# Layer norm on ScalarE, routing operands in PSUM and a new step order in a two-layer attention and expert kernel

## The diff under test

The normalisation moves from VectorE to ScalarE, as x times rstd plus a shift that GpSimd computes (minus mean times rstd). The routing's operands `th`, `th_out`, `wgt`, `wgt_rest` lie in the PSUM bank in which `gate` left the logits, so `gate`'s bank comes free with `wgt_ready`. Two small copies on VectorE become memsets on the tile of the maxima, and the sum of the two values a reduction. All four lists of steps are written anew. The matmuls stay the same but for `keep_warm`, 38 in place of 35.

```diff
 # GpSimd, root
                 link(pool.tensor_scalar(veps[b][:], mv[b][:, :, 1], EPS, None, ALU.add))
-                pool.tensor_tensor(rstd[b][:], veps[b][:], mhalf[:], ALU.pow).then_inc(rstd_ready[b], 1)
+                pool.tensor_scalar(shift[b][:], mv[b][:, :, 0], -1.0, None, ALU.mult)
+                link(pool.tensor_tensor(rstd[b][:], veps[b][:], mhalf[:], ALU.pow))
+                pool.tensor_tensor(shift[b][:], shift[b][:], rstd[b][:], ALU.mult).then_inc(rstd_ready[b], 1)
 # VectorE
-            def normalise(s, b):
-                dve.wait_ge(rstd_ready[b], s + 1)
-                for q in range(QT):
-                    dve.scalar_tensor_tensor(xn[b][:, q, :], xs[b][:, q, :], mv[b][:, q, 0:1],
-                                             rstd[b][:, q:q + 1].broadcast_to([P, D]), ALU.subtract,
-                                             ALU.mult).then_inc(xn_ready[b], 1)
 # ScalarE
+            def normalise(s, b):
+                act.wait_ge(rstd_ready[b], s + 1)
+                for q in range(QT):
+                    act.activation(xn[b][:, q, :], xs[b][:, q, :], ACT.Identity, bias=shift[b][:, q:q + 1],
+                                   scale=rstd[b][:, q:q + 1]).then_inc(xn_ready[b], 1)
-            def gate_tanh(b):
+            def gate_tanh(b, bank):
...
-                act.activation(th[:], lg[:], ACT.Tanh, scale=0.5).then_inc(gate_th, 1)
+                act.activation(ps[:, bank, QT * E0:2 * QT * E0].rearrange("p (q e) -> p q e", q=QT), lg[:], ACT.Tanh,
+                               scale=0.5).then_inc(gate_th, 1)
 # VectorE, route
+                th, th_out, wgt, wgt_rest = (ps[:, bank, i * QT * E0:(i + 1) * QT * E0].rearrange("p (q e) -> p q e", q=QT)
+                                             for i in range(1, 5))
...
-                mark(dve.scalar_tensor_tensor(vsum[:], top8[:, :, 0], 2.0, top8[:, :, 1], ALU.add, ALU.add))
-                link(dve.tensor_copy(top2[:, :, 0:2], top8[:, :, 0:2]))
-                mark(dve.reciprocal(vrec[:], vsum[:]))
+                link(dve.memset(top8[:, :, 2:8], 2.0))
+                mark(dve.tensor_reduce(vsum[:], top8[:, :, 0:3], AX.X, ALU.add))
                 for q in range(QT):
-                    mark(dve.match_replace(th_out[:, q, :], top2[:, q, :], th[:, q, :], -9.0))
+                    mark(dve.match_replace(th_out[:, q, :], top8[:, q, :], th[:, q, :], -9.0))
                 settle()
+                link(dve.reciprocal(vrec[:], vsum[:]))
...
-                mark(dve.scalar_tensor_tensor(wgt[:], th[:], 1.0, pick[:], ALU.add, ALU.mult))
+                mark(dve.scalar_tensor_tensor(wgt, th, 1.0, pick[:], ALU.add, ALU.mult))
 # VectorE, choose_end
-                link(dve.tensor_copy(m1[:, 0:1], m8[:, 0:1]))
-                link(dve.match_replace(work, m1[:], work, -1.0))
+                link(dve.memset(m8[:, 1:8], 9.0))
+                link(dve.match_replace(work, m8[:], work, -1.0))
 # TensorE, gate
-                claim([bank], gate_lg, b + 1)
+                claim([bank], wgt_ready, b + 1)
 # VectorE, order: the slot choice of half 0
-                (score_max, 1, 2, 0), (choose_start, 0, 6), (choose_round, 0, 0), (choose_round, 0, 1),
-                (score_max, 1, 3, 0), (choose_round, 0, 2), (choose_round, 0, 3), (choose_round, 0, 4),
...
+                (gate_up0, 33, 4), (router_scores, 0), (gate_up0, 34, 3), (choose_start, 0, 2), (choose_round, 0, 0),
+                (gate_up0, 35, 6), (choose_round, 0, 1), (choose_round, 0, 2), (residual, 1, 2, 5), (stats, 2, 2),
...
 # TensorE, order: batch 3 of the first attention, and the second one's batches 2 and 3
-                (less_max, 0, 2, 0), (scores_T, 0, 3, 4), (less_max, 0, 3, 4), (turn_att, 0, 1, 2),
...
+                (turn_x, 2, 0, 1), (down0, 1, 4, 6), (down0, 1, 5, 6), (down0, 1, 6, 6), (project_q, 1, 0, 1),
+                (down0, 1, 7, 6), (down0, 1, 8, 6), (scores, 1, 0, 0), (scores_T, 0, 3, 4), (less_max, 0, 3, 4),
...
+                (down0, 3, 7, 7), (down0, 3, 8, 7), (turn_x, 2, 2, 6), (keep_warm, 1, 5), (project_q, 1, 2, 7),
+                (keep_warm, 2, 6), (scores, 1, 2, 0), (keep_warm, 2, 7), (turn_x, 2, 3, 7), (keep_warm, 1, 6),
```

More of the change, by code:

```diff
@@ L117, in build @@
         rstd = [sb(f"rstd{b}", [P, QT]) for b in range(B)]
+        shift = [sb(f"shift{b}", [P, QT]) for b in range(B)]
         mhalf = sb("mhalf", [P, QT])
@@ L393, in _ @@
             for step, *at in (
[L394 to L403, removed]
@@ L404, in _ @@
-                (weigh0, 3, 6), (weigh0, 3, 7), (residual_base, 2, 2), (residual_base, 2, 3), (root, 2, 3),
+                (clear,), (fill, 0), (tau_heads,), (root, 0, 0), (fill, 1), (root, 0, 1), (fill_ones,), (root, 0, 2),
+                (residual_base, 0, 3), (residual_base, 0, 0), (residual_base, 0, 1), (residual_base, 0, 2),
+                (root, 0, 3), (k_block, 1), (root, 1, 0), (residual_base, 1, 0), (root, 1, 1), (residual_base, 1, 1),
+                (weigh0, 0, 0), (root, 1, 2), (weigh0, 0, 1), (weigh0, 0, 2), (weigh0, 0, 3), (residual_base, 1, 2),
@@ new lines, in _ @@
+                (weigh0, 0, 4), (weigh0, 0, 5), (weigh0, 0, 6), (weigh0, 0, 7), (weigh0, 1, 0), (weigh0, 1, 1),
+                (weigh0, 1, 2), (root, 2, 0), (weigh0, 1, 3), (weigh0, 1, 4), (weigh0, 1, 5), (weigh0, 1, 6),
+                (weigh0, 1, 7), (residual_base, 2, 0), (residual_base, 2, 1), (root, 2, 1), (weigh0, 2, 0),
+                (weigh0, 2, 1), (root, 3, 0), (root, 1, 3), (residual_base, 1, 3), (weigh0, 2, 2), (root, 3, 1),
+                (weigh0, 2, 3), (weigh0, 2, 4), (weigh0, 2, 5), (weigh0, 2, 6), (weigh0, 2, 7), (weigh0, 3, 0),
@@ L405, in _ @@
+                (weigh0, 3, 1), (weigh0, 3, 2), (weigh0, 3, 3), (weigh0, 3, 4), (weigh0, 3, 5), (weigh0, 3, 6),
+                (weigh0, 3, 7), (residual_base, 2, 2), (root, 2, 2), (residual_base, 2, 3), (root, 2, 3),
                 (gate_onehot, 0, 0), (gate_onehot, 0, 1), (root, 3, 2), (root, 3, 3), (gate_onehot, 1, 0),
@@ L557, in _ @@
[L557 to L561, removed]
@@ L592, in _ @@
-                (gelu, 1, 6, 6, 4), (gelu, 1, 7, 7, 5), (gatedT_copy, 1, 0, 4), (gatedT_copy, 1, 1, 3),
-                (gatedT_copy, 1, 2, 6), (gatedT_copy, 1, 3, 7), (gatedT_copy, 1, 4, 6),
+                (narrow_constants,), (ctx_twice,), (delta_copy, 6), (normalise, 0, 0), (head_delta,),
+                (xnT_copy, 0, 0, 7), (k_copy, 1, 3), (q_copy, 0, 0, 7), (rows_copy, 6), (normalise, 0, 1),
+                (normalise, 0, 2), (xnT_copy, 0, 1, 7), (xnT_copy, 0, 2, 6), (q_copy, 0, 1, 7), (q_copy, 0, 2, 6),
@@ new lines, in _ @@
+                (nmT_copy, 0, 0, 7), (normalise, 0, 3), (exp, 0, 0, 0, 4), (nmT_copy, 0, 1, 3), (exp, 0, 0, 1, 5),
+                (exp, 0, 0, 2, 6), (exp, 0, 0, 3, 7), (exp, 0, 1, 0, 0), (exp, 0, 1, 1, 1), (exp, 0, 1, 2, 2),
+                (exp, 0, 1, 3, 3), (att_u_copy, 0, 0, 1), (att_u_copy, 0, 1, 3), (nmT_copy, 0, 2, 7),
+                (xnT_copy, 0, 3, 2), (attT_copy, 0, 0, 7), (attT_copy, 0, 1, 5), (q_copy, 0, 3, 6),
+                (exp, 0, 2, 0, 0), (exp, 0, 2, 1, 1), (exp, 0, 2, 2, 2), (exp, 0, 2, 3, 3), (normalise, 1, 0),
@@ new lines, in _ @@
+                (att_u_copy, 0, 2, 3), (xnT_copy, 1, 0, 2), (tanh0, 0, 5), (gate_tanh, 0, 6), (tanh0, 1, 4),
+                (normalise, 1, 1), (tanh0, 2, 7), (attT_copy, 0, 2, 3), (tanh0, 3, 2), (wgtT_copy, 0, 5),
+                (tanh0, 4, 6), (spread_copy, 0, 0, 5), (xnT_copy, 1, 1, 7), (spread_copy, 0, 1, 1),
+                (spread_copy, 0, 2, 3), (spread_copy, 0, 3, 0), (spread_copy, 0, 4, 5), (gate_tanh, 1, 7),
+                (tanh0, 5, 5), (normalise, 1, 2), (tanh0, 6, 3), (spread_copy, 0, 5, 1), (xnT_copy, 1, 2, 6),
@@ new lines, in _ @@
+                (tanh0, 7, 2), (wgtT_copy, 1, 6), (tanh0, 8, 7), (tanh0, 9, 5), (tanh0, 10, 3), (tanh0, 11, 6),
+                (tanh0, 12, 7), (tanh0, 13, 5), (tanh0, 14, 7), (tanh0, 15, 6), (tanh0, 16, 5),
+                (spread_copy, 0, 6, 6), (spread_copy, 0, 7, 3), (tanh0, 17, 7), (spread_copy, 1, 0, 2),
+                (spread_copy, 1, 1, 1), (spread_copy, 1, 2, 5), (spread_copy, 1, 3, 6), (spread_copy, 1, 4, 0),
+                (spread_copy, 1, 5, 3), (spread_copy, 1, 6, 2), (gate_tanh, 2, 5), (normalise, 2, 0),
@@ new lines, in _ @@
+                (spread_copy, 1, 7, 7), (tanh0, 18, 3), (tanh0, 19, 2), (xnT_copy, 2, 0, 1), (nmT_copy, 0, 3, 4),
+                (q_copy, 1, 0, 1), (normalise, 2, 1), (exp, 0, 3, 0, 4), (exp, 0, 3, 1, 5), (nmT_copy, 1, 0, 2),
+                (wgtT_copy, 2, 4), (xnT_copy, 2, 1, 3), (exp, 0, 3, 2, 6), (tanh0, 20, 5), (q_copy, 1, 1, 4),
+                (exp, 0, 3, 3, 7), (spread_copy, 2, 0, 6), (exp, 1, 0, 0, 0), (exp, 1, 0, 1, 1), (exp, 1, 0, 2, 2),
+                (exp, 1, 0, 3, 3), (att_u_copy, 0, 3, 1), (att_u_copy, 1, 0, 3), (spread_copy, 2, 1, 2),
@@ new lines, in _ @@
+                (nmT_copy, 1, 1, 7), (exp, 1, 1, 0, 0), (exp, 1, 1, 1, 1), (attT_copy, 0, 3, 7), (exp, 1, 1, 2, 2),
```

(108 more changed lines are left out.)

150 lines of the change are left out of this document (9 added, 141 removed).

## The computation

```python
x = x + attention0(layernorm(x), ctx, tau, delta)     # 16 heads of 8, 64 keys
x = x + ffn0(layernorm(x))                            # hands back its input too
x = x + attention1(layernorm(x), ctx, tau, delta)
x = x + ffn1(layernorm(x))

def ffn0(x):                                          # 16 experts of 64, top 2 per token
    g = sigmoid(x @ gate_w + gate_b)
    v, i = top_k(g, 2);  v = v / v.sum(-1)
    # a dense evaluation of all experts is weighted by v at i, 0 elsewhere
    return x + shared_mlp(x) + sum_e weight_e * (silu(x @ wg_e) * (x @ wu_e)) @ wd_e

def ffn1(x):                                          # 8 experts of 512, each picks 65 tokens
    s = softmax(x @ router_w.T)
    gate, idx = top_k(s.T, 65)                        # per batch and expert
    y = gelu(x[idx] @ w1 + b1) @ w2 + b2
    return zeros.at[idx].add(y * gate)
```

## The kernel as it stood

| | |
|---|---|
| median of 2 runs | 205.18 us (205.13 to 205.24) |
| profiled execution | 203.51 us; its span in the trace 201.7 us |
| TensorE busy | 182.1 us (90%) |
| TensorE weight loads | 146.1 us (72%), beside the matmuls |
| VectorE busy | 136.1 us (67%), 403 instructions |
| ScalarE busy | 97.4 us (48%), 254 instructions |
| GpSimd busy | 61.1 us (30%), 102 instructions |
| chain that ended last | TensorE 51%, VectorE 36%, issue 6%, GpSimd 3%, ScalarE 2% |
| granted TensorE clock | full in all 40 slices |

### Its profile

One profiled execution on the slowest core, in us unless ns is written; L12 is line 12 of the kernel. 1 busy time (PEld: TensorE's weight loads), 2 busy tenths in 40 slices (PEclk: granted clock), 3 DMA queues, 4 the chain that ended last, 5 costly groups with the idle time before them and its releaser, 6 DMA issues.

```text
span 201.7 us, 4342 instructions
## 1 busy us (share of the span) xinstructions
PE 182.1 (90%) x1567; PEld 146.1 (72%) x1567; DVE 136.1 (67%) x403; ACT 97.4 (48%) x254; POOL 61.1 (30%) x102
## 2 busy tenths in 40 slices
PE   8978999999897969999999998857999689999985
PEld 2555667687685857786887975525889679999975
DVE  4789475399999887972589859989436997022131
ACT  4543543864463712339526422552669454544630
POOL 5496000320368657000465930004510007200000
PEclk9999999999999999999999999999999999999999
DMA  5999100000000000000000000000000000001001
GB/s 165 356 444 429 45 5 0 3 2 0 0 5 0 2 0 3 0 3 0 2 3 0 0 0 5 3 0 0 0 3 0 0 0 5 13 13 29 1 5 52
DMA packets 3479, 8.04 MB, mean 40 GB/s; under 512 B 513, under 2 KB 2689, under 8 KB 3202
## 3 DMA queue, kind: packets, MB, share of 16 engines
q1 hardware_dynamic: 3024, 7.37, 9.6%
q10 hardware_dynamic: 434, 0.39, 0.6%
HBM read 7.24 MB, written 0.52 MB: 38 GB/s over the span
## 4 chain that ended last, share of the span: by engine, by line
PE 51%; DVE 36%; issue 6%; POOL 3%; ACT 2%; POOLq 0%; DVEq 0%; ACTq 0%
PE ps L1074 6%; PE ps L1157 5%; PE ps L1168 5%; PE ps L1188 5%; DVE nm L684 4%; DVE rows L790 4%; PE ps L897 3%; DVE m L789 3%; DVE sg L748 3%; DVE hid L749 3%; DVE xn L658 3%; PE ps L1133 3%; PE ps L1096 3%; PE ps L961 3%; PE ps L985 3%
## 5 line engine op out<-in xcount | busy, mean ns | idle before, releaser
L391 POOL TENSOR_TENSOR hid<-hid,wb_sb 128x256 f32<-128x256 f32 x32 | 22.5, 729 | 24.7 <-ACT wb_sb L517 24.6
L546 ACT ACTIVATE wg_sb<-ps,cols_sb 128x130 f32<-128x130 f32 x64 | 17.8, 380 | 12.8 <-PE ps L1168 9.5
L474 ACT ACTIVATE probs<-ps 128x512 f32<-128x512 f32 x32 | 16.8, 609 | 11.8 <-PE ps L996 11.8
L1074 PE MATMUL ps<-xnT,wg_sb 128*128 128x256 f32 x72 | 21.8, 388 | 0.3 <-DVE xs L705 0.3
L510 ACT ACTIVATE sg<-ps 128x256 f32<-128x256 f32 (+1 forms) x36 | 13.7, 385 | 16.7 <-PE ps L1074 16.3
L684 DVE TENSOR_REDUCE nm<-ps 128x16 f32<-128x1024 f32 x16 | 18.8, 1218 | 4.3 <-PE ps L964 4.2
L381 POOL TENSOR_TENSOR hid<-hid,score 128x1040 f32<-128x1040 f32 x4 | 8.6, 2159 | 39.3 <-DVE hid L816 39.3
L1074 PE MATMUL ps<-xnT,wu_sb 128*128 128x256 f32 x64 | 19.0, 379 | 0.0
L748 DVE SCALAR_TENSOR_TENSOR sg<-sg,ps 128x256 f32<-128x256 f32 x32 | 13.3, 414 | 7.5 <-ACT sg L510 7.4
L1096 PE MATMUL ps<-wd_sb,hid 128*128 128x128 f32 x144 | 17.8, 276 | 0.0
L1157 PE MATMUL ps<-xsel,w_sb 128*128 128x130 f32 x128 | 16.2, 277 | 1.7 <-DVE yT L825 1.7
(11 more groups left out here) (141 smaller groups left out, 353.7 us busy)
## 6 DMA issues: line engine op xcount, KB each, us to landing
w_sb<-in_w SPq DMA_DIRECT2D x2, 2048.0 KB, 12.8
wg_sb<-in_wg SPq DMA_DIRECT2D x1, 576.0 KB, 6.0
xs<-in_x SPq DMA_DIRECT2D x4, 128.0 KB, 3.9
wu_sb<-in_wu SPq DMA_DIRECT2D x1, 512.0 KB, 7.1
wd_sb<-in_wd SPq DMA_DIRECT2D x1, 512.0 KB, 6.9
out_x<-xb SPq DMA_DIRECT2D x8, 64.0 KB, 1.6
wT_sb<-in_wT ACTq DMA_DIRECT2D x2, 128.0 KB, 3.5
wT_sb<-in_wT SPq DMA_DIRECT2D x1, 256.0 KB, 5.3
```

Of the source, the lines that this page charges most:

```text
L391: pool.tensor_tensor(h, h, wb_sb[:, m % NG0, :], ALU.mult).then_inc(hid0_ready, 1)
L474: act.activation(probs[n % 2][:, 2 * r:2 * r + 2, :], ps[:, bank, :].rearrange("p (j s) -> p j s", j=2), ACT.Exp, scale=ISQ).then_inc(prob ...
L546: ins = act.activation(hid1[e % 2][:, j, :], src, ACT.Gelu, bias=cols_sb[:, C_B1 + NJ * e + j:C_B1 + NJ * e + j + 1])
L1074: ins = pe.matmul(ps[:, bank, k * S:(k + 1) * S], w[:, e, :].rearrange("d e i -> d (e i)"), xnT[b][:], start=True, stop=True)
```

## On the chip

Run time went down by 3.3%.

| | before | after |
|---|---|---|
| median | 205.18 us | 197.78 us (196.98 to 198.50) |
| ratio, 95% interval | | 0.9669 (0.9631 to 0.9708) |
| profiled execution, its span | 203.51, 201.7 us | 198.14, 196.1 us |

The kernel is faster by 3.3%, 7.4 us between the medians and 5.6 us between the two spans. The runs of the kernel before lie between 202.6 and 205.6 us, and where they list a clock, the 15 of 32 that were granted the full TensorE clock took 202.6 to 203.4 us (the kernel after 197.0 to 197.8, about 5.6 less) and the 17 with a mean clock of 0.98 to 0.99 took 203.2 to 205.5. So its median differs from one set of runs to the next (205.18, 203.36, 204.90).

What follows compares the result with a forecast made beforehand. TensorE was taken to bound the kernel wherever fed, leaving its idle time to win: some 2.5 us (50 to 80) and 4 us (125 to 140), less 1.3 for the root, net 5: 205.2 becomes 200 us, range 195 to 205.5.

Steps and rivals of the forecast that it cites:

- TensorE bounds the kernel, its work stays, and the gain is its idle time where VectorE sets the pace: Whole kernel: TensorE busy 182.1 of 201.7 us, matmuls unchanged but three; only idle time where VectorE paces can be won.
- 2.5 us back of TensorE's idleness among the gated blocks: Between 50 and 80 us: of TensorE's 4.4 us of idleness, some 2.5 come back.
- 4 us back where the slots are chosen, filling matmuls included: Between 125 and 140 us: down projections of batches 2 and 3 cover the slot choice, some 4 us back.
- The routing's two operations get 0.6 us shorter per batch: Routing: with PSUM operands the weight operation (532 ns) and its bf16-writing neighbour fall near 194 ns, about 0.6 us per batch.
- The longer root and normalisation give 1.3 us back: Exposed layer norms: added GpSimd operations lose perhaps 0.3 us at each of four or five places, 1.3 us.
- the strongest way to the other side: Normalisations stuck in ScalarE's order delay transpositions, 0.5 us at ten norms; reordering worth 1 us: 209 us; over 2% slower 0.12.
- The deferred batch 3: First layer: the new order defers its batch 3; no size of its own was given.
- The sum itself: Whole kernel: some 2.5 and some 4 us won, 1.3 us given back, net 5 us: 205.2 becomes 200.

## Review

### Why the forecast's direction held, and which terms were wrong

**The main cause.** The change gains 7.4 us (205.18 to 197.78; about 5.6 where both were granted the full TensorE clock) because a lighter VectorE and a denser order come together. The order puts the first half's slot choice under the down projections; with its eight rounds alone moved back behind them the kernel took 204.75 us, 7.0 more. But in this order time added on VectorE ahead of that point is passed on nearly whole: with the normalisation alone back on VectorE the kernel took 207.00 us, and 205.94 with better places for it, 8.2 more: VectorE was busy 9.8 us more up to the last down projection, and that stretch became 7.8 us longer. With the routing alone back in SBUF it took 203.06, 5.3 more: 4.6 us more on VectorE from the first gated block to the last down projection, and 4.2 us more time. These losses do not add up to the gain; each takes most or all of it away. Neither half, as built, earns anything by itself: the new operations in the old order took 210.08 us, the new order with the old operations 210.56, both slower than the kernel before. In those two the normalisations were put where the other engine had run them in time and nothing else was re-ordered, so they show that the parts do not add up, not what each could reach with an order of its own; that was not tried. And in the trace of the first, 3.7 of the 5.8 us lost up to the last down projection are TensorE busy longer at a lower granted clock.

Point by point:

- *TensorE bounds the kernel, its work stays, and the gain is its idle time where VectorE sets the pace.* This held. TensorE's busy time went from 182.1 to 184.3 us, its idle time from 19.6 to 11.8.
- *2.5 us back of TensorE's idleness among the gated blocks.* The mechanism held, the size was low: from first gated block to last down projection TensorE idled 5.3 us before and 1.9 after, 3.4 back.
- *4 us back where the slots are chosen, filling matmuls included.* The place was right and the size too large. From the last down projection to the first gather 20.9 us became 16.8, but TensorE's idle time and filling matmuls there fell only from 7.3 to 4.8 us, 2.5 back; the other 1.7 us are matmuls of the second attention that now run behind the first gather. From the last down projection to the end the trace is 3.1 us shorter. What the sum left out is the clock behind the choice. With the rounds put back TensorE was busy 2.1 of the 5.4 us ahead of the first gather, was then granted 0.55 of its clock for 6.6 us, and the part behind the gather's start became 3.0 us longer. In the kernel before, 3.4 us of filling matmuls stand in that stage, and its profiled execution showed the full clock throughout; 17 of 32 listed executions of it did not.
- *The routing's two operations get 0.6 us shorter per batch.* This held for the two named: they took 532 and 470 ns and take 199 and 180, 0.62 us less. The term was too small for the routing, since the copy that became a memset (301 to 68 ns) and others gave 0.4 more: the lines that the change touches (the sum, the copy, the weights and their parts) came to 2.2 us per batch before and to 1.2 after.
- *The longer root and normalisation give 1.3 us back*, and in the strongest way to the other side, a normalisation stuck in ScalarE's list delays each transposition. Neither happened: this step failed. Root and normalisation are longer: 196 ns for the shift, and 484 ns (median) on ScalarE where VectorE took 346. But TensorE's idle time ahead of the transpositions fell from 3.3 to 0.7 us, the part spent waiting for the normalisation from 2.2 to 0.7. That takes the engine and the order together: in the new order with the normalisation on VectorE this wait was 5.4 us, and 1.0 with better places but 2.0 for score maxima instead; with the normalisation on ScalarE in the old order it was 2.8. ScalarE itself stood ready for 11.1 us in total, waiting for the shift; that the new order gives TensorE other work meanwhile is argued from these waits.
- *The deferred batch 3* was named and given no term. The first gated block starts 3.8 us earlier, and the stage that took the work over is 1.3 us longer. This too hangs on ScalarE: with the normalisation on VectorE the first gated block started at 40.1 to 40.5 us, about where it did before (40.8).
- *The sum itself* takes 2.5 us, where VectorE is relieved, and 4 us, where the order covers the slot choice, as gains that add. That is the step that was wrong in kind: with only the new operations, or only the new order, the kernel took 6.7 and 7.2 us more than the kernel before in the same set of runs (203.36 us). Between the traces the gain is 5.6 us, 2.5 up to the last down projection and 3.1 behind it, against 5 forecast: that is near in part by luck, since the loss charged for the root did not come and the 4 us did not come whole. The rest of the 7.4 goes with the clock: the traced execution of the kernel before had the full clock and took 203.51 us, where its median is 205.18.

### What to carry to other kernels

An order of steps and the durations it was made for are one design: price them together, and test a part by taking it out of the whole and not only by putting it alone into the old kernel. In a kernel of fixed lists, ask of a moved operation whether the engine that takes it is idle when its input comes, rather than whether the operation gets longer: here, in the new order, a slower normalisation on a freer engine was worth 8 us. And put long chains of small operations, like the rounds of a selection, under a long run of matmuls that needs nothing from their engine; here that was worth 7 us.
